# Edge attention with three buffers of gathered rows instead of five, and three instead of two of picked queries, turned one-hots and value halves

**Profile.** How to read it: one execution, slowest core, us unless ns; L and a number is a source line. 1 busy time by engine, 2 the same in 40 slices (tenths; PEclk the granted TensorE clock), 3 DMA queues, 4 the chain that set the end, 5 groups by cost and what they waited for, 6 DMA issues and landing times. The chain is left out here.

```text
span 1508.0 us, 18985 instructions
## 1 busy us (share of the span) xinstructions
PE 1008.5 (67%) x6305; PEld 634.0 (42%) x6305; DVE 867.5 (58%) x2139; ACT 519.8 (34%) x1014; POOL 422.4 (28%) x491
## 2 busy tenths in 40 slices
PE   2399899999999979543344563545545444568795
PEld 1278555455555535432233342333323232355453
DVE  4799656445446646644555665656656565575334
ACT  0499412111111111342334444444444344344101
POOL 3000000000000000045665565674656656500000
PEclk9955699999999989765756566676756756578998
DMA  5000240000000000152322222232322323208100
GB/s 149 12 1 1 79 138 1 8 0 8 0 15 14 21 11 1 56 154 78 89 83 81 74 84 81 80 97 65 88 77 84 97 72 87 81 8 187 25 21 23
DMA packets 49794, 87.84 MB, mean 58 GB/s; under 512 B 12429, under 2 KB 35488, under 8 KB 49459
## 3 DMA queue, kind: packets, MB, share of 16 engines
q0 software_dynamic: 20608, 55.20, 12.8%
q1 hardware_dynamic: 26610, 29.96, 7.4%
q10 hardware_dynamic: 2492, 1.61, 0.4%
HBM read 70.74 MB, written 15.98 MB: 58 GB/s over the span
## 5 line engine op out<-in xcount | busy, mean ns | idle before, releaser
L1439 POOL DMA_INDIRECT counts_all<-kv_d,counts_all x416 | 405.5, 975 | 284.5 <-issue 148.8
L865 PE MATMUL bank<-counts_all,parts 125*128 (+2 forms) x2100 | 413.2, 356 | 28.5 <-DVE parts L1061 10.0
L1579 PE MATMUL bank<-counts_all 125*128 125x128 f16 x1384 | 153.0, 274 | 307.3 <-ACT counts_all L1644 179.5
L865 PEld LDWEIGHTS bank<-counts_all,parts 125*128 125x128 f16 x2100 | 192.1, 98 | 234.2 <-issue 21.7
L1579 PEld LDWEIGHTS bank<-counts_all 125*128 125x128 f16 x1384 | 117.1, 125 | 358.2 <-ACT counts_all L1644 209.9
L1651 ACT CAST VAp<-counts_all 128x544 f16<-128x544 f32 x104 | 67.1, 645 | 363.8 <-remote 264.3
L1509 DVE TENSOR_TENSOR counts_all<-counts_all,bank 128x512 f32<-128x512 f32 x104 | 71.0, 683 | 204.1 <-issue 176.7
L1591 PE MATMUL bank<-VAp,parts 128*128 128x272 f16 x692 | 148.5, 360 | 43.5 <-issue 33.6
L1326 POOL IOTA iota_n<- 128x256 f16 x1 | 0.3, 349 | 563.1 <-POOLq L849 563.1
L1591 PEld LDWEIGHTS bank<-VAp,parts 128*128 128x128 f16 x692 | 84.8, 125 | 103.4 <-issue 72.7
L1487 DVE TENSOR_TENSOR VAp<-counts_all,VAp 128x544 f16<-128x544 f32 x104 | 74.7, 718 | 71.9 <-ACT VAp L1651 56.9
(11 more groups left out here) (239 smaller groups left out, 1149.9 us busy)
## 6 DMA issues: line engine op xcount, KB each, us to landing
counts_d<-counts_all SPq DMA_DIRECT2D x1, 6835.9 KB
counts_all<-kv_d,counts_all POOLq DMA_INDIRECT x416
counts_all<-counts_d SPq DMA_DIRECT2D x1, 6152.3 KB
kv_d<-counts_all SPq DMA_DIRECT2D x6, 448.0 KB
q_d<-counts_all SPq DMA_DIRECT2D x1, 1562.5 KB
x<-in_x SPq DMA_DIRECT2D x6, 250.0 KB
out<-z SPq DMA_DIRECT2D x6, 250.0 KB
inv_deg<-in_x SPq DMA_DIRECT2D x1, 1400.0 KB
```

The lines of the kernel that those rows point to most:

```text
L865: last = T.matmul(agg_ps[p][:, 0:w], pin[:, s, part, :], counts[:, s, bass.ds(b * BLK, w)], start=(s + part == 0), stop=(s + part == NT))
L1439: G.indirect_dma_start(out=out_rows, out_offset=None, in_=table_d, in_offset=bass.IndirectOffsetOnAxis(ap=index, axis=0)).then_inc(signal, 16)
L1579: last = T.matmul(ps[2 + n % 2][:, k * C:(k + 1) * C], ohT[n % 2][:, w, k, :], Q[:, GTILES[n][w], part, :], start=(w + part == 0), stop=(w ...
```

**Starting point.**

| | us |
|---|---|
| time, median of 3 (1503.92 to 1505.43) | 1504.59 |
| the profiled execution's own time | 1509.75 |
| its span in the profile | 1508.0 |
| TensorE busy in the span | 1008.5 (67%) |
| VectorE busy | 867.5 (58%) |
| ScalarE busy | 519.8 (34%) |
| GpSimd busy | 422.4 (28%) |

**Computes.**

```python
Q = (hn @ Wq).reshape(n, H, HD); K = (hn @ Wk).reshape(n, H, HD); V = (hn @ Wv).reshape(n, H, HD)
score = jnp.einsum('ehd,ehd->eh', K[src], Q[dst]) / np.sqrt(HD)
score = jnp.clip(score, -5.0, 5.0)
a = jnp.exp(score - smax[dst])
a = a / segment_sum(a, dst)[dst]
wV = segment_sum(V[src] * a[:, :, None], dst).reshape(n, DIM)
```

**Patch.** The ring of gathered rows gets three buffers instead of five. The picked rows of Q get three PSUM banks instead of two (bank 1 is added), the transposed one-hots (`ohT`) and the value halves (`VAp`) three buffers instead of two. TensorE and ScalarE run the spread, the one-hots and the picks three groups ahead instead of two. The spread of the target numbers uses one bank instead of two, so that it waits until ScalarE has read the group before.

```diff
-            RING = 5
+            RING = 3
+            DEEP = 3
...
-            VAp = [t(f"VAp{i}", [LANES, 2, GRP, VW], fp16) for i in range(2)]
-            ohT = [carve([TILE, 2, GRP, LANES], fp16) for _ in range(2)]
+            VAp = [carve([LANES, 2, GRP, VW], fp16) for _ in range(DEEP)]
+            ohT = [carve([TILE, 2, GRP, LANES], fp16) for _ in range(DEEP)]
...
+            pick_ps = [ps[2], ps[3], ps[1]]
...
                     def low_part(n):
                         dve.wait_ge(hi_part, n + 1)
-                        if n >= 2:
-                            dve.wait_ge(seg_done, n - 1)
+                        if n >= DEEP:
+                            dve.wait_ge(seg_done, n - DEEP + 1)
...
                     def spread(n):
-                        if n >= 2:
-                            pe.wait_ge(ohT_ready, n - 1)
-                        T.matmul(ps[n % 2][:, :], ident_h[0:NG, n:n + 1].to_broadcast([NG, LANES]), rel_rows[:, :],
+                        if n:
+                            pe.wait_ge(away_ready, n)
+                        T.matmul(ps[0][:, :], ident_h[0:NG, n:n + 1].to_broadcast([NG, LANES]), rel_rows[:, :],
                                  start=True, stop=True).then_inc(spread_done, 1)
 
                     def pick(n):
                         pe.wait_ge(ohT_ready, n + 1)
-                        if n >= 2:
-                            pe.wait_ge(prod_ready, n - 1)
+                        if n >= DEEP:
+                            pe.wait_ge(prod_ready, n - DEEP + 1)
...
-                        spread(0)
-                        spread(1)
-                        pick(0)
-                        spread(2)
-                        pick(1)
+                        for n in range(DEEP):
+                            spread(n + 1)
+                            pick(n)
                         for g in range(NG):
-                            if g + 3 < NG:
-                                spread(g + 3)
+                            if g + DEEP + 1 < NG:
+                                spread(g + DEEP + 1)
                             if g >= 2:
                                 sums(g - 2)
-                            if g + 2 < NG:
-                                pick(g + 2)
+                            if g + DEEP < NG:
+                                pick(g + DEEP)
...
                     def high_part(n):
                         act.wait_ge(va_ready, n + 1)
-                        if n >= 2:
-                            act.wait_ge(seg_done, n - 1)
-                        S.copy(VAp[n % 2][:, 0, :, :], VA[n % 2][:, :, :]).then_inc(hi_part, 1)
+                        if n >= DEEP:
+                            act.wait_ge(seg_done, n - DEEP + 1)
+                        S.copy(VAp[n % DEEP][:, 0, :, :], VA[n % 2][:, :, :]).then_inc(hi_part, 1)
...
-                            if g + 2 < NG:
-                                distances(g + 2)
+                            if g + DEEP < NG:
+                                distances(g + DEEP)
...
-                            if g + 2 < NG:
-                                turned_one_hots(g + 2)
+                            if g + DEEP < NG:
+                                turned_one_hots(g + DEEP)
```

More of the change, by code:

```diff
@@ L1484, in low_part @@
                         dve.wait_ge(hi_part, n + 1)
-                        if n >= 2:
-                            dve.wait_ge(seg_done, n - 1)
-                        V.tensor_tensor(VAp[n % 2][:, 1, :, :], VA[n % 2][:, :, :], VAp[n % 2][:, 0, :, :],
+                        if n >= DEEP:
+                            dve.wait_ge(seg_done, n - DEEP + 1)
+                        V.tensor_tensor(VAp[n % DEEP][:, 1, :, :], VA[n % 2][:, :, :], VAp[n % DEEP][:, 0, :, :],
                                         ALU.subtract).then_inc(lo_part, 1)
@@ L1509, in _ @@
                             V.tensor_tensor(prod[:, :, :], kv[:, r, :, 0:C],
-                                            ps[2 + g % 2][:, 0:GRP * C].rearrange("p (k c) -> p k c", k=GRP),
+                                            pick_ps[g % DEEP][:, 0:GRP * C].rearrange("p (k c) -> p k c", k=GRP),
                                             ALU.mult).then_inc(prod_ready, 1)
@@ L1578, in pick @@
                                 for part in range(2):
-                                    last = T.matmul(ps[2 + n % 2][:, k * C:(k + 1) * C], ohT[n % 2][:, w, k, :],
+                                    last = T.matmul(pick_ps[n % DEEP][:, k * C:(k + 1) * C], ohT[n % DEEP][:, w, k, :],
                                                     Q[:, GTILES[n][w], part, :], start=(w + part == 0), stop=(w + part == nw))
@@ L1591, in sums @@
                                 last = T.matmul(tile_ps[tile % 2], oh16[:, n % OHS, k, w * TILE:w * TILE + LANES],
-                                                VAp[n % 2][:, :, k, :], start=(n == FIRST_OF[tile] and k == 0),
+                                                VAp[n % DEEP][:, :, k, :], start=(n == FIRST_OF[tile] and k == 0),
                                                 stop=(n == LAST_OF[tile] and k == GRP - 1))
@@ L1633, in distances @@
                         for w in range(nw):
-                            last = S.activation(away[0:TILE, w, :, :].rearrange("p k n -> p (k n)"), ps[n % 2][0:TILE, :], ACT.Abs,
+                            last = S.activation(away[0:TILE, w, :, :].rearrange("p k n -> p (k n)"), ps[0][0:TILE, :], ACT.Abs,
                                                 bias=lane_bias[0:TILE, w:w + 1])
@@ L1639, in turned_one_hots @@
                         act.wait_ge(away_ready, n + 1)
-                        if n >= 2:
-                            act.wait_ge(qe_done, n - 1)
+                        if n >= DEEP:
+                            act.wait_ge(qe_done, n - DEEP + 1)
                         nw = len(GTILES[n])
                         flat = lambda tile: tile.rearrange("p w k n -> p (w k n)")
-                        S.activation(flat(ohT[n % 2][:, 0:nw, :, :]), flat(away[0:TILE, 0:nw, :, :]), ACT.Relu,
+                        S.activation(flat(ohT[n % DEEP][:, 0:nw, :, :]), flat(away[0:TILE, 0:nw, :, :]), ACT.Relu,
                                      bias=lane_bias[0:TILE, 2:3], scale=-1.0).then_inc(ohT_ready, 1)
@@ L1655, in _ @@
                         S.copy(rel_rows[:, :], ps[1][:, :].bitcast(fp16)[0:NG, 0:GRP * LANES]).then_inc(rel_step, 1)
-                        for n in range(2):
+                        for n in range(DEEP):
                             distances(n)
```

**Forecast.** GpSimd's gathers and its waits for ring room set the edge loop's pace; 20 to 25 us gained on the high half, against 5 to 10 us of new row waits, gave about -15 us: 1490 us, range 1430 to 1555.

**Effect.** The edit saved 2.8% of the run time.

The kernel after takes 1463.54 us (median of 4, 1460.25 to 1468.76) against 1505.01 us before: a ratio of 0.9724, with a 95% interval of 0.970 to 0.9749, or 41.5 us less. The forecast was 1490 us, 15 us less. The profiled execution took 1460.25 us, with a span of 1457.5 us, so the two spans differ by 50.5 us.

The account below looks back on a forecast made before the run.

Parts of the forecast that it names:

- a fixed cost of a stop: Edge loop: each cycle of four or five groups costs about 7 us beyond its gathers, unchanged by the smaller ring.
- the sum: Whole kernel: gain from fewer waits for the high half less new waits for rows, about -15 us.
- the ring: Gathered rows in the edge loop: three full buffers last a cycle with little to spare, 5 to 10 us new waits.
- the halves: VectorE's 56.7 us of waits for the high half mostly go; about 20 to 25 us reaches the end.
- Later stalls: Edge loop: with one more group in hand some stalls begin later; no separate size given.
- the spread of the target numbers through one bank: TensorE in the edge loop: using one bank costs it nothing that shows.
- The way to the other side: Edge loop: cycles hold three groups instead of 4.5, costing about 80 us, 1585 us; chance of slower 0.40.

**Why the prediction was right in its direction and too small.**

**The main cause.** In this loop GpSimd's gathers set the pace, and what they lose are stops: about 4.5 groups of gathers, then a stop because the ring of buffers for the gathered rows is full. VectorE cannot free a buffer, since signals of TensorE reach it late while gathers run: in one stall before the change the records had the picks (the rows of Q that VectorE multiplies with K) done 15.6 us before VectorE began that product, and it began 3.1 us after GpSimd had stopped. A stop ends when VectorE, let go, has worked its group up to the product of V, which frees a buffer. Before the change VectorE was held last at the product of K, 4.3 us ahead of GpSimd's restart (12 of 22 stops), or at the low half of the values, 2.7 us ahead (10); with third buffers of picks, one-hots and halves it is held at its own one-hots, 2.1 us ahead (22 of 23). So GpSimd's stops shrank from 22 with 135.8 us to 23 with 92.7 us in all. Of these 43.1 us, 30.6 are VectorE's work from its release to the restart (77.2 to 46.6 us in all), and 12.5 are the time from the last gather to the release (58.6 to 46.1 us).

By the medians the kernel became 41.5 us faster. The two profiled spans differ by 50.5 us: besides the 43.1 us the work behind the last gather took 14.0 us less, and the gathers themselves took 5.8 us more.

That the place where VectorE is held counts was shown by moving its one-hots ahead of the product of K, with all third buffers kept: the work from release to restart grew from 46.6 to 102.6 us, the time to the release stayed (44.0 us), and the kernel took 1.0021 (0.9998 to 1.0045) of the time before the change.

**The wrong step: a fixed cost of a stop.** The prediction took about 7 us a stop as fixed, 3 us until VectorE goes on and 4 us until a buffer is free, and let the third buffers act only on VectorE's waits for the high half of the values (56.7 us, of which 20 to 25 us were to reach the end). The second part was the very thing that the change cut, from 3.5 to 2.0 us on average; the first fell from 2.7 to 2.0 us, and the mean stop from 6.2 to 4.0. This term was put at zero and measured 43.1 us.

What the sum did count, the ring and the halves, was run by itself, with picks and one-hots left at two: 1495.72 us against 1507.24, 11.5 us less for the forecast 15. But that near hit is luck: the stops fell only from 135.8 to 130.5 us, and the work behind the last gather, which the sum did not have, from 22.4 to 8.2 us. The rest of the way, from a ratio of 0.9927 to 0.9724, came with the third picks and one-hots and the work three groups ahead, on which the forecast put nothing but that some stalls would begin later.

The trace of the kernel before had what was needed for the missed step: behind the held product of K come the reduction, the clip, the low half and the one-hots before the product of V, and each is in VectorE's line of work; what was missing was to ask at which instruction VectorE would be held next, when the first wait is gone.

**Smaller steps.** The working put 530 us of gathers and 135.8 us of stops into a stage of 645 us, where they sum up to 666; the trace has 661.8 us from the first gather to the last. Later stalls would have made fewer stops, and there were 23 for 22. That the spread of the target numbers through one bank instead of two costs nothing was not tried by itself. ScalarE waits 127.7 us for the spread after the change; but with two banks, in the run with a ring of three and third halves only, it waited 146.1 us.

**The ring: right in the main.** The forecast was that three buffers suffice, for 5 to 10 us of new waits for rows. With the ring of three alone the kernel measured 0.9962 (0.9936 to 0.9989) of the time before. That is a balance of two things, one of which the prediction did not have: the stops rose by 15.4 us (135.8 to 151.2), and the work behind the last gather fell from 22.4 to 8.3 us. The kernel with the third buffers and the ring still at five measured 0.9762 (0.9731 to 0.9792), so the buffers carry the gain; its interval overlaps with that of the whole change (0.970 to 0.9749) and does not tell whether the ring adds to it.

**The halves: right that they matter, wrong how.** The forecast saw the gain in VectorE's waits for the high half. With only the value halves put back to two the time was 0.9995 (0.9971 to 1.002) of that before; with a ring of three and the halves as the only third buffers it was 0.9927 (0.9904 to 0.9949). Neither the halves nor the rest gain much alone. With the halves as the only third buffers VectorE was held at the product of K again, in 15 stops. With the halves put back to two it was held at the low half in 27 of 28 stops, 2.7 us or less ahead of the restart. That is nearer than before the change, and yet nothing was gained: there were five more stops than in the kernel after, and VectorE was let go 2.9 us after the last gather on average instead of 2.0. So the place is not all; the number of stops and the time to the release count too, and what sets them was not shown.

**The way to the other side did not come.** Slower, with three groups to a stop, would have made 35 stops; there were 23. VectorE's waits for rows to land came to 23.5 us in the loop, more than the 5 to 10 us put on them, but with 23 stops for 22 this did not make a cycle shorter.

**What stays open.** Without gathers (left out after five groups) the kernel took 1247.1 us in a single execution and the late signals vanished, so they come with the gathers. Which part of a gather holds TensorE up, its issue by GpSimd or its traffic, was not tried. The trace shows TensorE's signals raised late; whether the results themselves were there before, it does not tell, as the ends of matmuls are modelled. Late fetches of instructions do not explain the stall of 15.6 us: it lies between 812.8 and 828.4 us of the span, and the trace has no fetch between 809.3 and 833.5 us. Why there were more stops with the ring of three alone (27) and with two value halves (28) was not settled either.

**What to carry to other kernels.**

When the engine that sets the pace stops for a buffer, follow the time from the release of the engine that frees it to the instruction that frees it: all work of that engine in between is paid at every stop, though it is busy only part of the time. Waits that can be long belong behind the instruction that frees the buffer, or at least late in the group. More buffers help when they move the first place where the engine can be held; in this kernel the buffers that share the late producer had to grow together. A wait that the profile puts down to "issue" or "remote" can be on a producer whose record ended long ago: count the instructions per group to find which.

**What the runs showed of the hardware.**

- While GpSimd gathered without pause, signals of TensorE were raised long after the end of their records. In the kernel before, in 18 groups in which VectorE was held over 2 us at the product of K, the signal of the picks came 8.2 to 17.0 us after their record, and in one more 24.8 us. At 828 us five signals of TensorE came within 0.32 us, for records that end from 812.8 to 828.2. Ahead of that, from 819 to 826 us, TensorE's matmuls came singly, 1.4 us apart.
- This ended about when GpSimd stopped: VectorE went on 0.1 to 4.7 us after the last gather's end in the 22 stops before the change. Without gathers VectorE and ScalarE showed almost nothing of it (2.2 and 2.0 us), TensorE's signals came 0.01 us after their records in the median, and the loop from the first gather to the last sums took 420.6 us instead of 684.2.
- Between VectorE and ScalarE no such lateness showed: with gathers running, after the change, a product of V ended at 819.93 and ScalarE's high half of it began at 819.96.
